# Keys and values stored by feature and the last block projected tile by tile, in the first stage of an eight-layer kernel

## The diff under test

Keys and values are stored in SBUF as feature, then head, where before they were head, then feature; the copy that writes them now writes in sequence and reads PSUM in steps, and the products on VectorE and GpSimd read 16 neighbouring values in a row. The last block's output is turned, copied and projected tile by tile into a PSUM tile of its own, with the bias product ahead of the wait. The slots of the third and fourth block's tail move up by one.

```diff
+        lastP = S.ps("last_yP", [P, TB, P])
+        y_of = lambda b: lastP if b == NB - 1 else yP
...
-        out_slot = {4 * b + 6: b for b in range(NB)}
-        proj_slot = {4 * b + 7: b for b in range(NB)}
-        stats_slot = {4 * b + 9 - 2 * (b == NB - 1): b for b in range(NB)}
-        add_slot = {min(4 * b + 11, NT + 2 * b - 2): b for b in range(NB)}
+        out_slot = {4 * b + 6: b for b in range(NB - 1)}
+        proj_slot = {4 * b + 7: b for b in range(NB - 1)}
+        LAST = NT - TB
+        tile_slot = {n: j for j, n in enumerate((LAST + 3, LAST + 4, LAST + 5))}
+        stats_slot = {min(4 * b + 9, NT + 2 * (b - 2)): b for b in range(NB)}
+        add_slot = {min(4 * b + 11, NT + 2 * b - 3): b for b in range(NB)}
...
+                def turn_tile(j):
+                    pe.wait_ge(s_o, LAST + j + 1)
+                    if j == 0:
+                        pe.wait_ge(s_oT, NB - 1)
+                    else:
+                        pe.wait_ge(s_tileT, j)
+                    pe.transpose(turnP[:, j * P:(j + 1) * P], o[:, (NB - 1) % 2, j, :], M.eye).then_inc(s_tileP, 1)
+
+                def project_tile(j):
+                    pe.matmul(lastP[:, j, :], M.ones[0:1, :], M.row("l0_bproj"), start=True, stop=False)
+                    pe.wait_ge(s_tileT, j + 1)
+                    last = pe.matmul(lastP[:, j, :], oT[:, j * P:(j + 1) * P], M.w("l0_proj"), start=False, stop=True)
+                    if j == TB - 1:
+                        last.then_inc(s_y, 1)
...
+                    if n in tile_slot:
+                        if tile_slot[n] > 0:
+                            project_tile(tile_slot[n] - 1)
+                        turn_tile(tile_slot[n])
                     if n in proj_slot:
                         project_out(proj_slot[n])
+                project_tile(TB - 2)
+                turn_tile(TB - 1)
+                project_tile(TB - 1)
...
-                    act.copy(kv[:, n % NKV, :, :].rearrange("p c (g d) -> p c g d", d=D),
-                             qkvP[n % 2][:, :].rearrange("p (g c d) -> p c g d", c=3, d=D)[:, 1:3, :, :]).then_inc(s_kv, 1)
+                    act.copy(kv[:, n % NKV, :, :].rearrange("p c (d g) -> p c d g", d=D),
+                             qkvP[n % 2][:, :].rearrange("p (g c d) -> p c d g", c=3, d=D)[:, 1:3, :, :]).then_inc(s_kv, 1)
...
+                def tile_turned(j):
+                    act.wait_ge(s_tileP, j + 1)
+                    if j == 0:
+                        act.wait_ge(s_y, NB - 1)
+                    act.copy(oT[:, j * P:(j + 1) * P], turnP[:, j * P:(j + 1) * P]).then_inc(s_tileT, 1)
...
+                    if n in tile_slot:
+                        tile_turned(tile_slot[n])
+                    if n == LAST + 5:
+                        tile_turned(TB - 1)
                     if n in stats_slot:
                         tail(stats_slot[n])
...
-                    v = kv[:, m % NKV, 1, :].rearrange("p (a g d) -> p a d g", a=1, d=D).broadcast_to([P, H, D, H])
+                    v = kv[:, m % NKV, 1, :].rearrange("p (a d g) -> p a d g", a=1, d=D).broadcast_to([P, H, D, H])
...
-                    k = kv[:, n % NKV, 0, :].rearrange("p (g d) -> p d g", d=D)
+                    k = kv[:, n % NKV, 0, :].rearrange("p (d g) -> p d g", d=D)
```

More of the change, by code:

```diff
@@ L345, in head_mix @@
         s_y, s_x = S.sem("y_ready"), S.sem("x_updated")
+        s_tileP, s_tileT = S.sem("last_tiles_turned"), S.sem("last_tiles_ready")
         own_dve = S.sem("own_dve")
@@ L463, in tail @@
                     for j in range(TB):
-                        last = act.activation(yP[:, j, :], yP[:, j, :], ACT.Identity,
+                        last = act.activation(y_of(b)[:, j, :], y_of(b)[:, j, :], ACT.Identity,
                                               scale=tco[:, RSTD, j:j + 1], bias=tco[:, SHIFT, j:j + 1])
@@ L584, in tail_stats @@
                     dve.wait_ge(s_y, b + 1)
-                    stats(lambda j: yP[:, j, :], tst, tmv, tco, s_tvar, s_tshift, b)
+                    stats(lambda j: y_of(b)[:, j, :], tst, tmv, tco, s_tvar, s_tshift, b)
                 def add(b):
                     dve.wait_ge(s_tapp, b + 1)
-                    dve.tensor_tensor(M.X[:, bass.ts(b, TB), :], yP[:, :, :], M.X[:, bass.ts(b, TB), :], ALU.add).then_inc(s_x, 1)
+                    dve.tensor_tensor(M.X[:, bass.ts(b, TB), :], y_of(b)[:, :, :], M.X[:, bass.ts(b, TB), :], ALU.add).then_inc(s_x, 1)
                 dve.memset(fmv[:, :, 2:3], EPS).then_inc(s_eps, 1)
```

## What the kernel has to compute

```python
def _L0_attn_ref(x, Wqkv, Wproj, bproj):          # x: (1, 2048, 128) here
    N_HEADS, SCALE = 16, 8.0
    qkv = jnp.einsum('bnm,fm->bnf', x, Wqkv)
    qkv = qkv.reshape(b, n, N_HEADS, -1)           # per head: 8 of q, 8 of k, 8 of v
    dh = qkv.shape[3] // 3
    q, k, v = (qkv[..., :dh], qkv[..., dh:2 * dh], qkv[..., 2 * dh:])
    scores = jnp.einsum('bnhd,bngd->bnhg', q, k) / SCALE
    attn = jax.nn.softmax(scores, axis=-1)
    out = jnp.einsum('bnhg,bngd->bnhd', attn, v)
    out = out.reshape(b, n, -1)
    return jnp.einsum('bni,mi->bnm', out, Wproj) + bproj
```

## The kernel as it stood

| | before |
|---|---|
| time, median of 3 runs | 1835.48 us |
| time of the profiled execution | 1833.62 us |
| its span | 1831.8 us |
| its mean granted clock of TensorE | 0.828 |
| busy over the whole span: TensorE, VectorE, ScalarE, GpSimd | 1390.6, 1139.8, 569.6, 408.9 us |
| first stage's products on VectorE, first and last start | 14.9, 132.5 us |
| first stage's last addition to x ends | 163.98 us |

### One profiled run, no edit

One profiled execution on the slowest core, in us unless ns is written; L12 is line 12 of the kernel. 1 busy time (PEld: TensorE's weight loads), 2 busy tenths in 40 slices (PEclk: granted clock), 3 DMA queues, 4 the chain that ended last, 5 costly groups with the idle time before them and its releaser, 6 DMA issues. The chain is left out here.

```text
span 1831.8 us, 24744 instructions
## 1 busy us (share of the span) xinstructions
PE 1390.6 (76%) x8546; PEld 781.4 (43%) x8546; DVE 1139.8 (62%) x2952; ACT 569.6 (31%) x975; POOL 408.9 (22%) x424
## 2 busy tenths in 40 slices
PE   5874577699999998799969964278845588778657
PEld 3652233233333222366643333135533377667525
DVE  6995576478889993145542238677746466666544
ACT  2111224366676778322212311001101322222122
POOL 4763312311010010000001112233311132332311
PEclk9885666689999999899989976688875787787769
DMA  3000000000000000100000000000000000000000
GB/s 134 1 1 23 12 13 1 1 1 2 2 2 2 2 2 2 69 1 1 0 1 1 1 0 0 1 0 1 0 1 0 1 0 0 0 0 0 0 1 23
DMA packets 6712, 13.72 MB, mean 7 GB/s; under 512 B 417, under 2 KB 4706, under 8 KB 6242
## 3 DMA queue, kind: packets, MB, share of 16 engines
q1 hardware_dynamic: 6626, 12.60, 1.9%
HBM read 11.36 MB, written 1.05 MB: 7 GB/s over the span
## 5 line engine op out<-in xcount | busy, mean ns | idle before, releaser
L1100 DVE TENSOR_REDUCE l1b_max_parts<-l1b_ring 128x1 f32<-128x512 f32 (+3 forms) x640 | 349.6, 604 | 62.3 <-PE l1b_ring L958 34.7
L1058 ACT ACTIVATE l1b_probs<-l1b_stP 128x1024 f32<-128x1024 f32 (+3 forms) x320 | 269.6, 894 | 114.9 <-PE l1b_stP L971 71.2
L954 PE MATMUL l1b_ring<-l_kT,l_qT 64*128 64x512 bf16 (+3 forms) x640 | 197.4, 391 | 29.3 <-DVE l1b_max_parts L1100 18.8
L971 PE MATMUL l1b_stP<-l_qT,l_kT 64*128 64x512 bf16 (+3 forms) x640 | 148.4, 388 | 13.5 <-DMA l_qT<-l1b_neg_max_rows 10.3
L988 PE MATMUL l1b_oP<-l1b_probs,l_v_ones 128*9 128x512 f32 (+3 forms) x1280 | 154.8, 558 | 0.0
L954 PEld LDWEIGHTS l1b_ring<-l_kT,l_qT 64*128 64x128 bf16 x640 | 52.4, 96 | 199.5 <-DVE l1b_max_parts L1100 163.2
L1183 POOL TENSOR_TENSOR l1b_reciprocal<-l1b_o_tokens,l1b_minus_one 128x16 f32<-128x16 f32 x16 | 46.9, 2931 | 285.6 <-ACT l1b_o_tokens L1067 285.6
L503 POOL TENSOR_TENSOR l_prod<-l_pr,l_kv 128x2048 f32<-128x2048 f32 x16 | 87.4, 5469 | 26.6 <-ACT l_pr L453 26.6
L1434 DVE TENSOR_TENSOR l1d_act<-l1d_silu,l1d_vP 128x512 f32<-128x512 f32 x64 | 43.7, 687 | 76.7 <-ACT l1d_silu L1364 75.3
L161 PE MATMUL l_front_bank<-weights,l_front_out 128*128 128x128 f32 x80 | 17.1, 352 | 81.8 <-DVEq L183 81.8
L390 PE MATMUL l_scP<-l_prod,weights 128*128 128x256 f32 x256 | 72.3, 446 | 6.6 <-DVE l_prod L524 6.6
(11 more groups left out here) (412 smaller groups left out, 2860.7 us busy)
## 6 DMA issues: line engine op xcount, KB each, us to landing
weights<-in_w_dram SPq DMA_DIRECT2D x1, 2759.0 KB, 12.4
l1b_angles<-in_angles_dram SPq DMA_DIRECT2D x4, 512.0 KB, 4.4
l_expert_weights<-in_experts_w_dram SPq DMA_DIRECT2D x1, 2048.0 KB, 8.5
l_qT<-l1b_neg_max_rows SPq DMA_DIRECT2D x64, 3.0 KB
l_expert_weights<-in_experts_w_dram SPq DMA_DIRECT2D x1, 1024.0 KB, 10.5
out_dram<-x SPq DMA_DIRECT2D x1, 1024.0 KB, 4.5
weights<-in_w_dram SPq DMA_DIRECT2D x1, 963.0 KB, 14.1
x<-in_x_dram SPq DMA_DIRECT2D x1, 768.0 KB, 5.9
```

Of the source, the lines that this page charges most:

```text
L954: last = pe.matmul(scP[:, 0:w], M.QT[half, g, h // 2, t * P:(t + 1) * P], M.KT[half, g, h // 2, c * BL:c * BL + w], start=True, stop=c < qc)
L971: last = pe.matmul(stP[p][:, h, r * P:BL], M.KT[half, g, p, kt * P:(kt + 1) * P], M.QT[half, g, p, qc * BL + r * P:(qc + 1) * BL], start=T ...
L1058: act.activation(PT[:, e % PROBS, 2 * p:2 * p + 2, r * P:BL], stP[p][:, :, r * P:BL], ACT.Exp, scale=float(1.0 / np.sqrt(np.float32(D)))). ...
L1100: dve.tensor_reduce(mx[:, c, t % TB, h:h + 1], source(it)[:, 0:score_width(t, c)], AX.X, ALU.max).then_inc(s_free["D"], 1)
```

## Forecast, written ahead of the run

VectorE was taken to pace the first stage; 23 us from its tiles plus 4 us at the stage's end made 27 us, giving 1808 us, range 1801 to 1820.

## Measured

Faster: a run takes 1.4% less time than it did.

| | before | after |
|---|---|---|
| time, median | 1835.53 us (4 runs) | 1808.36 us (4 runs, 1807.11 to 1811.88) |
| ratio | | 0.9855, 95% interval 0.9838 to 0.9872 |
| time of the profiled execution | 1833.62 us | 1809.07 us |
| its span | 1831.8 us | 1807.3 us |
| first stage: the last product on VectorE ends | 136.35 us | 113.84 us |

The change took 27.2 us off (23.5 to 29.7 by the interval). In the two profiled executions the first stage ends 25.6 us earlier, 22.5 of them by the end of the last product and 3.1 after it; the seven later stages take 1667.8 and 1668.9 us, the same within what they vary by in all the runs here (1665.9 to 1668.9).

A forecast was written before the change was run, and what follows sets the result against it.

The forecast's parts named there:

- VectorE as the pace-setter: First stage, third to last product: VectorE, busy 104.51 of 106.8 us, sets the pace at 8.04 us a tile.
- The cost of the stride: VectorE's product of queries and keys: 3870 ns would become about 2.25 us read in sequence, 1.6 us less a tile.
- The loop's 23 us: First stage's tiles: from 8.22 to about 6.7 us each, near 1.5 us gained over 15 to 16 tiles.
- Stalls behind TensorE's projections: First stage: TensorE at 6.3 us a tile lies just under VectorE's 6.4, so a few stalls, about 6.7 us a tile.
- The strongest way to end slower: First stage: TensorE held at the lower clock, about 10.6 us a tile, 38 us lost, 1870 us; slower given 0.03.
- The end of the stage, 4 us: Last division to last statistics: 2 to 3 us instead of 7.7; with ScalarE's waits counted, 4 us gained.
- Two losses: Stage's end: ScalarE awaits the third projection before the last exponential; its third tail can delay the third tile's copy; 4 us counted.
- ScalarE's copy, which now gathers from PSUM: First stage, ScalarE: the copy now gathers from PSUM, but the engine has slack; no size given.

## Review

### Why the prediction was right, and which of its terms were not

**The main cause.** The kernel became 27.2 us faster because VectorE, which sets the pace of the first stage, no longer reads the keys 32 bytes apart: its product of 2048 elements fell from 3870 to 2282 ns, 16 times. With the keys' layout alone the kernel is 19.3 us faster; the values' layout beside it brings this to 24.8; the tile-by-tile end gives the small rest. That the total came within 0.4 us of the forecast, 1808.36 against 1808, is partly luck: the profiled executions show 22.5 us up to the end of the last product, where 23 were forecast, and 3.1 behind it, where 4 were, and single executions of the new kernel lie up to 4.8 us apart.

**VectorE as the pace-setter: right.** It was busy 104.51 of 106.80 us in the loop, between the starts of the third and the last product, and a saving on it was forecast to shorten every tile. The tile went from 8.22 to 6.68 us; 6.7 was forecast.

**The cost of the stride, worked out from sequential operations of 256 and 512 elements: right.** 2.25 us were forecast and 2.28 measured. That the stride of the keys was the cause was left as a condition; it holds. With the same order of features and heads but the keys 4, 8, 16 and 32 bytes apart, the product took 2.28, 2.28, 3.83 and 3.88 us.

**The loop's 23 us: right in sum, with a condition left out.** The last product ends 22.5 us earlier. The prediction put this to VectorE's product and gave GpSimd's shorter product no term of its own. With the keys' layout alone a tile takes 7.14 us and not 6.7: in the loop VectorE then waits 2.7 us for GpSimd's products of 5451 ns, and 3.9 us for TensorE's score sums. With the values stored the same way GpSimd's products fall to 4507 ns, and the waits for them to 0.3 us. By the medians the values' layout alone is worth 2.7 us (1.3 to 4.6) and, on top of the keys', 5.5; how much of these 5.5 is GpSimd's waits and how much TensorE's is not settled. GpSimd's 6.03 us a tile before, against the 6.4 to which VectorE was to fall, was the number in which this could be read.

**Stalls behind TensorE's projections: a few, as forecast.** In the loop VectorE waits 1.0 us for TensorE's score sums in the whole change, at a granted clock of 0.96; 2.4 us at 0.92 with both layouts and the old end; 3.9 us at 0.88 with the keys alone. The longest single wait, 2.84 us with the keys alone, stands behind 16 matmuls that took 5.65 us at a granted clock of 0.64, and 3.62 us in the whole change at 1.00. In the first tiles VectorE waits 2.69 us for the loaded weights, where it was 0.6. The strongest way to end slower, TensorE held at the lower clock, did not come: its granted clock rose from 0.84 to 0.96 in the loop. The bulk of the gain isn't the clock's, as VectorE had waited only 0.2 us for TensorE's sums before; but with the shorter product these waits are 1.0 to 3.9 us, least where the clock was highest. What raised the clock, no run here tells.

**The end of the stage, 4 us: the term that was mis-sized.** It measured 3.1 us, and of these 1.8 come from GpSimd's shorter last two products, which no term had; the tile-by-tile tail is worth 1.3 us in the traces. After the last division it does what was forecast, 7.74 to 2.85 us. Two losses were foreseen in words and priced together at about 1 us: the last exponential, which on ScalarE stands behind the third block's projection, and the third tile's copy behind the third block's normalisation. The wait for the third block's projection cost 3.57: with the exponential put ahead of the copy of the last block's first tile, which waits for that projection, and the third block's statistics a slot later, the stage's end took 20.95 us in place of 24.52, and the kernel 30.9 us less than before. The third tile's copy did stand behind the normalisation too, from 127.24 to 130.36 us; what that cost by itself is not shown. By the medians the tile-by-tile end without the new layouts gives 4.4 us (2.2 to 5.7); its profiled execution shows 1.7 at the stage's end, and how much of the 4.4 is its own stays open.

**ScalarE's copy, which now gathers from PSUM: right.** It was to have slack; it did not even grow, 362 ns before and after.

### What to carry to other kernels

Look at the byte step of the innermost dimension of each operand that an engine without gaps reads: here one copy in another order, at no cost to the engine that made it, took 1.6 us off each operation of 3.9. When that engine becomes shorter, hold its new time per tile against the busy time per tile of the other engines: one that now comes close is waited for. Shortening GpSimd's product too gave about a fifth of this gain, and TensorE, at 6.3 us a tile, was waited for where its clock was low. A wait put into the order of an engine that is itself idle costs what stands behind it: here a copy that was not yet needed held up an exponential that was.

### What the runs showed of the hardware

- VectorE's product of 2048 f32 elements, one operand in PSUM and repeated, the other in SBUF: 2.28 us at steps of 4 and 8 bytes, 3.78 to 3.88 at 16 and 3.84 to 3.91 at 32. A gap of one element cost nothing.
- GpSimd's product of the same size: 4.49 to 4.53 us at 4 bytes, 4.63 to 4.64 at 8, 5.51 to 5.54 at 16, 5.37 to 5.54 at 32. The Trainium skill, "GPSIMD Engine Reference", section "7. Performance pitfalls for Q7 kernels", puts the loss beyond 8 bytes, at half as much time again; these runs agree with the place, but the loss from 8 to 16 bytes is 19%.
- ScalarE's copy of 256 elements from PSUM took 362 ns whether it read PSUM in runs of 8 elements or one by one 96 bytes apart. Written to SBUF 8 bytes apart it took 0.38 to 0.40 us, and 0.60 to 0.61 at 16 bytes.
- TensorE's 16 matmuls for two tiles of score sums took 5.65 us where its granted clock was 0.64 (keys alone, 101.33 to 106.98 us) and 3.62 us at 1.00 (whole change, 96.22 to 99.84 us).
- GpSimd's product did not change with VectorE's: 5451 ns beside VectorE's 2281, 5469 beside 3870.
